# Token stages of a convolution and expert kernel: one image's statistics and power moved between the two images' transposes and DMAs

## The chip, the cores and the metric

The kernel runs on the 8 cores of one Trainium2 chip. Each core runs the same program on its own share of the batch. The metric is the device time of the slowest core in microseconds; the time before is the median of 3 runs.

## The reference

The input x is (256, 128, 32, 32): 256 images of 128 channels and 1024 positions. All is float32.

```python
x = x + conv_ref(ln_c(x), P, lam, gamma, beta)   # LN over channels; per channel a 32x32 product
                                                 # over rows; leaky ReLU; batch norm over all images
t = to_tokens(x)                                 # (B, 1024 tokens, 128)
t = t + ffn_ref(ln_t(t), gate_w, gate_b, w1, w2)
```

The part `ffn_ref` is a layer in which each of 64 experts chooses tokens:

```python
logits = einsum('bsd,ed->bse', x, gate_w) + gate_b
probs = softmax(logits, axis=1)                  # over the tokens of an image
vals, idx = top_k(probs.transpose(0, 2, 1), 8)   # 8 tokens for each expert
pooled = weighted sum of the 8 tokens            # (B, 64, 128)
h = gelu([pooled, 1] @ weight1[e]); out = [h, 1] @ weight2[e]
outputs[token] += out[e] * vals                  # added back at the chosen tokens
```

## The kernel before

A core owns 32 of the 256 images. The batch norm needs sums over all 256, so each core first walks the convolution over all of them (L482 to L502 on TensorE, L671 to L741 on ScalarE, L857 to L919 on DVE, L1029 to L1080 on POOL), which takes the first two thirds of the time. In the last chunks, its own images' results stay in `arena_g`.

Then come the token stages, `run_phase2` (L357). A step `step2(p)` exists for each engine, and each engine runs its own body in its written order; semaphores tie them together. There are 16 pairs of images, `NP` = 16. One step works on several pairs at once: `first` on pair p+2, `early` on pair p+1, `mid` on pair p, `late` on pair p-1, and `later` and `last_` on pairs before. The flags say whether such a pair exists. A pair has two images, written (q, 0) and (q, 1).

What happens to an image on its way through:

- `turn_y` (L928 to L933, DVE): a stream transpose of 128x1024, which puts the convolution's result into its natural order. It signals `ty_ready`.
- `scaled_y` (L748 to L752, ScalarE): the batch norm's scale and bias. Signals `t_ready`.
- `add` (L1098 to L1102, POOL): an accumulating DMA that adds the input image `own_x[n]` on top, 512 KB. Signals `x1_sum`. POOL itself issues it.
- `turn_x1` (L535 to L541, TensorE): eight 128x128 transposes into PSUM; waits for `x1_sum`.
- `copy_x1` (L754 to L759, ScalarE): copies that to SBUF; signals `tx_copied`.
- `stats` (L936 to L944, DVE): four batch-norm statistics instructions over the copied image; waits for `tx_copied`; signals `tx_stats`.
- `rstd` (L1088 to L1096, POOL): variance plus epsilon (L1092), then the power -0.5 (L1095); waits for `tx_stats`; signals `r_ready`.
- `logits` (L543 to L550, TensorE): the gate's product for both images of the pair.
- the product L958 (DVE), named `ls` after its output: logits times the power, for both images at once. It waits for `l_ready` and for `r_ready` of both images.
- L561 (TensorE) turns `ls`; L967 (DVE) takes the eight largest; L969 and L971 make the bias; L774 and L775 (ScalarE) are the exponential; L952 (DVE) marks the chosen ones by replacing matches; L1108 (POOL) subtracts; L586 (TensorE) turns the result; L979 (DVE) scales it; L573 (TensorE) pools the tokens.

The order before is, in a step, on DVE: match L952 (pair p-1), `ls` L958 (p), `turn_y` (p+2, 0), `turn_y` (p+2, 1), maximum L967 and the bias, `stats` (p+1, 0), `stats` (p+1, 1), product L979, reciprocal L982. On POOL: subtraction L1108, `add` (p+2, 0), `add` (p+2, 1), `rstd` (p+1, 0), `rstd` (p+1, 1). On ScalarE, which the change does not touch: `copy_x1` (p+1, 0), `scaled_y` (p+2, 0), `copy_x1` (p+1, 1), `scaled_y` (p+2, 1), exponential (p), and the pooled rows of older pairs. SyncE issues the stores of the match matrices (L406) and then the loads of the experts' weights (L417, L425), each on a condition of these steps or on a buffer that comes free.

After the token stages follow the experts: 16 groups of four, with weights streamed in, and then the sums into the output images.

Of the kernel before, what the change touches and what calls it, by code (L numbers as in the profile page):

```python
# [87 lines left out]
def wait_for(eng, semaphore, count):  # L88

    if count > 0:  # L90
        eng.wait_ge(semaphore, count)


def metaformer_program(nc, own_x, own_tiles, rest_tiles, conv_p, lam, gamma, beta, gate_w, gate_b,
# [4 lines left out]
    with ExitStack() as ctx:  # L99
# [114 lines left out]
        def slot(n):  # L214

            return spare if n == 0 else arena_g[:, (n - 1) * HW:n * HW]

        def y_of(n):
            return arena_g[:, n * HW:(n + 1) * HW]
# [613 lines left out]
        def _(dve):  # L833
# [91 lines left out]
            def wide(r):  # L925
                return r.unsqueeze(2).to_broadcast((P, 16, E))

            def turn_y(q, b):  # L928

                n = 2 * q + b  # L930
                wait_for(dve, ty_ready, n)
                dve.transpose(slot(n).rearrange("p (s a k) -> p a k s", a=WQ, k=KW),  # L932
                              y_of(n).rearrange("p (q a k) -> p a k q", k=KW, a=WQ)).then_inc(ty_ready, 1)  # L933

            def step2(p, first, early, mid, late, later, last_):
                def stats(q, b):  # L936
                    place = x1t[q % 4, b]
                    st = st2[b]
                    wait_for(dve, tx_copied, 2 * q + b + 1)
                    wait_for(dve, r_ready, 2 * q + b - 1)  # L940
                    for k in range(0, 8, 2):
                        last = dve.bn_stats(st[:, k:k + 2, :].rearrange("p k t -> p (k t)"),  # L942
                                            place[:, k:k + 2, :].rearrange("p k c -> p c k"))
                    last.then_inc(tx_stats, 1)  # L944

                if late:

                    wait_for(dve, e8_done, p)
                    wait_for(dve, mt_ready, p - 1)
                    wait_for(dve, m_out[(p - 1) % 2], 16 * ((p - 1) // 2))  # L950
                    dve.memset(small[:, 4:5], 0.0)
                    dve.match_replace(out=mm_[(p - 1) % 2], in_to_replace=ex8, in_values=ex, imm_value=0.0).then_inc(match_done, 1)  # L952
                if mid:

                    wait_for(dve, l_ready, p + 1)
                    wait_for(dve, r_ready, 2 * p + 2)
                    wait_for(dve, lt_ready, p)
                    dve.tensor_tensor(ls.rearrange("p k (b e) -> p (k b) e", e=E), psm, wide(r2[p % 3]), ALU.mult).then_inc(ls_done, 1)  # L958
                if first:
                    turn_y(p + 2, 0)  # L960
                    turn_y(p + 2, 1)
                if mid:

                    wait_for(dve, lt_ready, p + 1)
                    wait_for(dve, e8_done, p)
                    dve.memset(small[:, 4:5], 0.0)
                    dve.max(mx8, pslt).then_inc(max_done, 1)  # L967
                    wait_for(dve, max_done, p + 1)
                    dve.tensor_tensor(small[:, 0:1], mx8[:, 0:1], gate_b_col[:, :], ALU.add).then_inc(nb_step, 1)  # L969
                    wait_for(dve, nb_step, p + 1)  # L970
                    dve.tensor_tensor(small[:, 1:2], gate_b_col[:, :], small[:, 0:1], ALU.subtract).then_inc(nb_ready, 1)  # L971
                if early:
                    stats(p + 1, 0)
                    stats(p + 1, 1)
                if late:

                    wait_for(dve, mt_ready, p)
                    wait_for(dve, pool_ready, p - 1)
                    dve.tensor_tensor(mt.rearrange("p k (b e) -> p (k b) e", e=E), pst, wide(r2[(p - 1) % 3]), ALU.mult).then_inc(mt_taken, 1)  # L979
                if mid:  # L980
                    wait_for(dve, e_done, p + 1)
                    dve.reciprocal(inv[:, p:p + 1], small[:, 2:3]).then_inc(inv_ready, 1)  # L982


            dve.wait_ge(y_dve, quads_before(STEPS))
            dve.wait_ge(y_act, STEPS // 2)
            step2(-2, first=True, early=False, mid=False, late=False, later=False, last_=False)

            dve.wait_ge(bn_sum, 1)
# [10 lines left out]
            dve.wait_ge(bn_rs, 3)  # L1000
            dve.tensor_scalar(bn_b, bn[:, 4:5], -1.0, None, ALU.mult).then_inc(bn_step, 1)
            run_phase2(step2, -1)

            dve.wait_ge(pt_taken, NP)
# [16 lines left out]
        def _(pool):  # L1021
# [65 lines left out]
            def step2(p, first, early, mid, late, later, last_):  # L1087
                def rstd(q, b):  # L1088

                    wait_for(pool, mt_taken, q - 2)  # L1090
                    wait_for(pool, tx_stats, 2 * q + b + 1)
                    pool.tensor_scalar(var2[:, b, :], st2[b][:, :, 2], 1.0 / P, EPS_T,  # L1092
                                       ALU.mult, ALU.add).then_inc(v_ready, 1)
                    wait_for(pool, v_ready, 2 * q + b + 1)
                    pool.tensor_tensor(r2[q % 3].rearrange("p (k b) -> p b k", b=2)[:, b, :], var2[:, b, :],  # L1095
                                       neg_half[:, 0:8], ALU.pow).then_inc(r_ready, 1)  # L1096

                def add(q, b):  # L1098

                    n = 2 * q + b  # L1100
                    wait_for(pool, t_ready, n + 1)
                    pool.dma_start(slot(n), own_x[n, :, :], accum_op=ALU.add).then_inc(x1_sum[n % 4], 16)  # L1102

                if late:

                    wait_for(pool, match_done, p)
                    here = mm_[(p - 1) % 2]
                    pool.tensor_tensor(here, ex, here, ALU.subtract).then_inc(m_ready, 1)  # L1108
                if first:
                    add(p + 2, 0)  # L1110
                    add(p + 2, 1)
                if early:
                    rstd(p + 1, 0)
                    rstd(p + 1, 1)

            run_phase2(step2, -2)
            wait_summed(pool)
            pool.wait_ge(m_ready, NP)
# [42 lines left out]
```

## Time and profile before

| what | value |
|---|---|
| median of 3 runs | 1178.16 us (1176.61 to 1178.75) |
| profiled execution | 1189.52 us |
| busy share of DVE, ScalarE, POOL, TensorE | 77%, 64%, 62%, 54% |
| token stages on the slowest core | about 762 to 1000 us |

The spans of the eight cores in the profiled execution run from 1173.8 to the slowest core's. The page is of the slowest core. Times in the rows below are microseconds from the start of its span. In a list in order of time the columns are: start, duration, engine, line, operation, output and input by name, shapes, and how many instructions of that kind are merged in the row; in brackets stands how long the engine sat idle before it, and what released it.

### The profile page before, as it was taken

The numbers are of one execution on the slowest core, as the hardware profiler recorded it, in microseconds if no ns is written. First come the engines' busy times: TensorE is split into PE (matmuls) and PEld (weight loads), VectorE is DVE, ScalarE is ACT, GpSimd is POOL, SyncE is SP. The second block draws the span as 40 slices with busy tenths as digits, with TensorE's granted clock in tenths as the row PEclk, the third lists the DMA queues.
The fourth block names the chain that finished last, engine by engine and source line by source line (L and its number), as shares of the span: only waits on it lengthen the run. The fifth ranks groups of instructions, "written<-read, shape, count | busy, mean of one in ns | idle before, by whom it ended". The sixth has DMA issues, their size and how long they took to land.

```text
span 1188.0 us, 48958 instructions; the slowest of 8 cores (1173.8 to 1188.0 us)
## 1 busy us (share of the span) xinstructions
PE 645.0 (54%) x19593; PEld 489.9 (41%) x19593; DVE 912.8 (77%) x2084; ACT 760.5 (64%) x1560; POOL 734.1 (62%) x1745
## 2 busy tenths in 40 slices
PE   0054545555545554655544565556776775767372
PEld 0043434444434433433433444446666674434221
DVE  4788898999999999989988896658999983111084
ACT  2588888989988988977978898534554552000010
POOL 3798887998888888878878795136566552000000
PEclk9998555555555555555555555567888889797797
DMA  9975484375476366365264430055565557999999
GB/s 225 321 214 160 151 264 173 140 285 194 140 242 212 130 234 215 113 247 187 103 253 176 145 146 4 3 103 112 125 128 122 126 108 233 302 306 312 284 316 338
DMA packets 70126, 225.50 MB, mean 190 GB/s; under 512 B 4300, under 2 KB 8268, under 8 KB 69772
## 3 DMA queue, kind: packets, MB, share of 16 engines
q1 hardware_dynamic: 58156, 187.77, 47.4%
q0 software_dynamic: 4608, 16.78, 8.2%
q10 hardware_dynamic: 7136, 17.83, 4.5%
q8 instruction: 155, 2.54, 0.9%
q14 instruction: 71, 0.58, 0.2%
HBM read 196.15 MB, written 26.08 MB: 187 GB/s over the span
## 4 chain that ended last, share of the span: by engine, by line
issue 28%; PE 23%; POOL 14%; ACT 11%; DMA 10%; DVE 9%; ACTq 1%; SPq 1%; DVEq 0%; POOLq 0%
PE ps L497 17%; DMA arena_w<-weight 7%; POOL arena_g L1052 7%; ACT arena_g L719 6%; POOL arena_w L1095 3%; DMA arena_g<-rest_tiles 2%; ACT arena_w L685 2%; DVE arena_s L864 2%; PE ps L658 2%; DVE arena_g L932 1%; DVE arena_g L1018 1%; PE ps L561 1%; DVE arena_w L967 1%; PE ps L540 1%; DVE arena_s L893 1%
## 5 line engine op out<-in xcount | busy, mean ns | idle before, releaser
L497 PE MATMUL ps<-arena_g,arena_w 32*32 32x128 f32 x16384 | 376.7, 410 | 330.1 <-issue 271.7
L497 PEld LDWEIGHTS ps<-arena_g,arena_w 32*32 32x32 f32 x16384 | 290.6, 135 | 415.9 <-issue 388.8
L1052 POOL TENSOR_SCALAR arena_g<-arena_w,arena_s 128x128 f32<-128x128 f32 x538 | 236.3, 464 | 7.5 <-POOL arena_s L1044 7.5
L1052 POOL TENSOR_SCALAR arena_g<-arena_g,arena_s 128x128 f32<-128x128 f32 x538 | 237.9, 466 | 4.1 <-POOL arena_s L1044 4.1
L893 DVE BATCH_NORM_STATS2 arena_s<-arena_w 128x6 f32<-128x512 f32 x392 | 239.9, 671 | 0.2 <-issue 0.2
L685 ACT ACTIVATE arena_w<-ps 128x2048 f32<-128x2048 f32 x112 | 185.2, 1653 | 74.6 <-PE ps L497 71.8
L864 DVE BATCH_NORM_STATS2 arena_s<-arena_w 128x6 f32<-128x256 f32 x512 | 169.7, 408 | 10.5 <-DMA arena_w<-rest_tiles 10.5
L864 DVE BATCH_NORM_STATS2 arena_s<-arena_g 128x6 f32<-128x256 f32 x512 | 169.7, 408 | 8.7 <-DMA arena_g<-rest_tiles 8.5
L719 ACT ACTIVATE arena_g<-arena_w,arena_s 128x128 f32<-128x128 f32 x418 | 167.7, 485 | 7.1 <-POOL arena_s L1044 7.0
L719 ACT ACTIVATE arena_g<-arena_g,arena_s 128x128 f32<-128x128 f32 x418 | 167.8, 485 | 5.7 <-POOL arena_s L1044 5.7
L1102 POOL DMA_DIRECT2D arena_g<-own_x x31 | 27.6, 891 | 77.4 <-ACT arena_g L752 75.5
L759 ACT ACTIVATE arena_w<-ps 128x1024 f32<-128x1024 f32 x32 | 32.7, 1022 | 63.0 <-PE ps L540 63.0
L813 ACT ACTIVATE arena_s<-ps 128x512 f32<-128x512 f32 x16 | 9.6, 598 | 90.9 <-PE ps L614 90.9
L1014 DVE COPY arena_w<-ps 128x128 f32<-128x128 f32 x16 | 4.7, 292 | 80.9 <-PE ps L634 76.6
L932 DVE STREAM_TRANSPOSE arena_g<-arena_g 128x1024 f32<-128x1024 f32 x31 | 65.1, 2099 | 1.7
L872 DVE RECIPROCAL arena_s<-arena_s 128x32 f32<-128x32 f32 x64 | 22.3, 348 | 55.8 <-ACT arena_s L668 55.4
L540 PE MATMUL ps<-ident,arena_g 128*128 128x128 f32 x248 | 45.5, 345 | 28.2 <-DMA arena_g<-own_x 18.2
L752 ACT ACTIVATE arena_g<-arena_g,bn 128x1024 f32<-128x1024 f32 x31 | 38.4, 1239 | 35.0 <-DVE arena_g L932 34.4
L1095 POOL TENSOR_TENSOR arena_w<-arena_w,neg_half 128x8 f32<-128x8 f32 x32 | 52.9, 1653 | 4.7
L1034 POOL TENSOR_SCALAR arena_s<-arena_s 128x32 f32<-128x32 f32 x64 | 14.6, 228 | 65.0 <-DVE arena_s L872 61.5
L540 PEld LDWEIGHTS ps<-ident,arena_g 128*128 128x128 f32 x248 | 39.0, 183 | 30.2 <-issue 30.2
L942 DVE BATCH_NORM_STATS2 arena_w<-arena_w 128x6 f32<-128x256 f32 x128 | 44.3, 419 | 8.4 <-ACT arena_w L759 8.1
(130 smaller groups left out, 1030.6 us busy)
## 6 DMA issues: line engine op xcount, KB each, us to landing
arena_g<-rest_tiles SPq DMA_DIRECT2D x28, 2048.0 KB, 15.1
arena_w<-rest_tiles SPq DMA_DIRECT2D x27, 2048.0 KB, 9.9
arena_w<-weight SPq DMA_DIRECT2D x32, 1024.0 KB, 14.1
arena_g<-own_x POOLq DMA_DIRECT2D x31, 512.0 KB, 5.9
out<-arena_g ACTq DMA_DIRECT2D x31, 512.0 KB, 14.2
arena_w<-own_tiles SPq DMA_DIRECT2D x4, 2048.0 KB, 8.8
arena_g<-own_tiles SPq DMA_DIRECT2D x4, 2048.0 KB, 12.3
m_scratch<-arena_w SPq DMA_DIRECT2D x16, 512.0 KB, 2.6
```

What stands on the lines that cost most here:

```text
L497: last = pe.matmul(half[S * j:S * j + S, w * 512 + b * COLS:w * 512 + (b + 1) * COLS], pw[rows, j * QUADS + q, :], z[g % 2][rows, :, :, (4 ...
L540: last = pe.transpose(psx[b][:, k, :], slot(2 * q + b)[:, k * P:k * P + P], ident[:, :])
L685: act.activation(evicted(m)[:, :, 0:cut_at], half[:, :, 0:cut_at], ACT.Prelu, alpha=NEG_SLOPE).then_inc(v_done, 1)
L719: last = act.activation(home(n)[:, k, :, :], raw(n)[:, k, :, :], ACT.Identity, bias=ln_nmr[i][:, s:s + 1], scale=ln_r[i][:, s:s + 1])
L752: act.activation(here, here, ACT.Identity, bias=bn_b, scale=bn_a).then_inc(t_ready, 1)
L759: act.activation(x1t[q % 4, b].rearrange("p k c -> p (k c)"), psx[b], ACT.Copy).then_inc(tx_copied, 1)
L864: last = dve.bn_stats(st[:, s:s + 2, :].rearrange("p k t -> p (k t)"), raw(GI * u + b)[:, k:k + 2, :, :].rearrange("p k q j -> p q j k"))
L893: dve.bn_stats(y_st[g % 2][:, t, b, :, :].rearrange("p h t -> p (h t)"), src).then_inc(y_dve, 1)
L932: dve.transpose(slot(n).rearrange("p (s a k) -> p a k s", a=WQ, k=KW), y_of(n).rearrange("p (q a k) -> p a k q", k=KW, a=WQ)).then_inc(ty_ ...
L942: last = dve.bn_stats(st[:, k:k + 2, :].rearrange("p k t -> p (k t)"), place[:, k:k + 2, :].rearrange("p k c -> p c k"))
L1052: last = pool.tensor_scalar(home(n)[:, k, :, :], raw(n)[:, k, :, :], ln_r[i][:, s:s + 1], ln_nmr[i][:, s:s + 1], ALU.mult, ALU.add)
L1095: pool.tensor_tensor(r2[q % 3].rearrange("p (k b) -> p b k", b=2)[:, b, :], var2[:, b, :], neg_half[:, 0:8], ALU.pow).then_inc(r_ready, 1)
```

## The change

On DVE, the four statistics of image (p+1, 0) move from behind the maximum to between the two transposes of pair p+2. On POOL, `rstd` (p+1, 0) moves from behind the second accumulating DMA to between the two. No instruction is added or taken out, and no wait is changed in itself.

```diff
--- before.py
+++ after.py
@@ -958,6 +958,9 @@
                     dve.tensor_tensor(ls.rearrange("p k (b e) -> p (k b) e", e=E), psm, wide(r2[p % 3]), ALU.mult).then_inc(ls_done, 1)
                 if first:
                     turn_y(p + 2, 0)
+                if early:
+                    stats(p + 1, 0)
+                if first:
                     turn_y(p + 2, 1)
                 if mid:
 
@@ -970,7 +973,6 @@
                     wait_for(dve, nb_step, p + 1)
                     dve.tensor_tensor(small[:, 1:2], gate_b_col[:, :], small[:, 0:1], ALU.subtract).then_inc(nb_ready, 1)
                 if early:
-                    stats(p + 1, 0)
                     stats(p + 1, 1)
                 if late:
 
@@ -1108,9 +1110,11 @@
                     pool.tensor_tensor(here, ex, here, ALU.subtract).then_inc(m_ready, 1)
                 if first:
                     add(p + 2, 0)
+                if early:
+                    rstd(p + 1, 0)
+                if first:
                     add(p + 2, 1)
                 if early:
-                    rstd(p + 1, 0)
                     rstd(p + 1, 1)
 
             run_phase2(step2, -2)
```

## Rows read from the trace of the kernel before

**Rows 1.** The head of the page: span and cores.
```profile
span 1188.0 us, 48958 instructions; the slowest of 8 cores (1173.8 to 1188.0 us)
```

**Rows 2.** DVE in order of time: the product ls of steps 1 and 14.
```profile
802.68 1.22 DVE L958 TENSOR_TENSOR arena_w<-ps,arena_w 128x1024 f32<-128x1024 f32 x1 [1.49 <-POOL arena_w L1095]
...
971.45 1.23 DVE L958 TENSOR_TENSOR arena_w<-ps,arena_w 128x1024 f32<-128x1024 f32 x1 [0.59 <-POOL arena_w L1095]
```

**Rows 3.** Waits of DVE, 790 to 975 us: total us, times, longest us.
```profile
DVE arena_w L958 <- POOL arena_w L1095: 15.2, 15, 5.1
```

**Rows 4.** DVE in order of time: one step (906.57) and the next ls.
```profile
906.57 1.22 DVE L958 TENSOR_TENSOR arena_w<-ps,arena_w 128x1024 f32<-128x1024 f32 x1 [0.60 <-POOL arena_w L1095]
907.71 4.31 DVE L932 STREAM_TRANSPOSE arena_g<-arena_g 128x1024 f32<-128x1024 f32 x2
911.91 1.25 DVE L967 MAX8 arena_w<-ps 128x8 f32<-128x1024 f32 x1
...
913.70 2.77 DVE L942 BATCH_NORM_STATS2 arena_w<-arena_w 128x6 f32<-128x256 f32 x8
...
919.60 1.23 DVE L958 TENSOR_TENSOR arena_w<-ps,arena_w 128x1024 f32<-128x1024 f32 x1 [0.73 <-POOL arena_w L1095]
```

**Rows 5.** POOL in order of time: the same step, and the DMA before it.
```profile
898.75 0.93 POOL L1102 DMA_DIRECT2D arena_g<-own_x  x1 [3.00 <-ACT arena_g L752]
...
911.69 0.93 POOL L1102 DMA_DIRECT2D arena_g<-own_x  x1 [2.97 <-ACT arena_g L752]
914.55 0.87 POOL L1102 DMA_DIRECT2D arena_g<-own_x  x1 [1.93 <-ACT arena_g L752]
...
915.79 1.66 POOL L1095 TENSOR_TENSOR arena_w<-arena_w,neg_half 128x8 f32<-128x8 f32 x1
...
917.79 1.64 POOL L1095 TENSOR_TENSOR arena_w<-arena_w,neg_half 128x8 f32<-128x8 f32 x1
```

**Rows 6.** DVE and POOL in the step before: statistics and power.
```profile
900.82 2.75 DVE L942 BATCH_NORM_STATS2 arena_w<-arena_w 128x6 f32<-128x256 f32 x8
...
902.76 1.67 POOL L1095 TENSOR_TENSOR arena_w<-arena_w,neg_half 128x8 f32<-128x8 f32 x1
```

**Rows 7.** ScalarE in the step of 906.57: second scaling and exponential.
```profile
912.77 1.23 ACT L752 ACTIVATE arena_g<-arena_g,bn 128x1024 f32<-128x1024 f32 x1
...
913.90 1.10 ACT L774 ACTIVATE arena_w<-ps,arena_w 128x1024 f32<-128x1024 f32 x1
```

**Rows 8.** TensorE's two turns of that step; all accumulating DMAs, issue to landing.
```profile
905.30 1.94 PE L540 MATMUL ps<-ident,arena_g 128*128 128x128 f32 x8 [3.24 <-DMA arena_g<-own_x]
...
909.78 1.86 PE L540 MATMUL ps<-ident,arena_g 128*128 128x128 f32 x8
...
DMA to landing us min/median/max: 5.4/5.9/7.3
```

**Rows 9.** ScalarE and DVE in step 14: second copy, statistics.
```profile
976.72 1.02 ACT L759 ACTIVATE arena_w<-ps 128x1024 f32<-128x1024 f32 x1 [3.71 <-PE ps L540]
976.85 2.85 DVE L942 BATCH_NORM_STATS2 arena_w<-arena_w 128x6 f32<-128x256 f32 x8
```

**Rows 10.** Step -1 in order of time, and the ls behind it.
```profile
780.43 1.43 DVE L942 BATCH_NORM_STATS2 arena_w<-arena_w 128x6 f32<-128x256 f32 x4 [6.79 <-ACT arena_w L759]
782.00 0.86 POOL L1102 DMA_DIRECT2D arena_g<-own_x  x1 [8.50 <-ACT arena_g L752]
783.01 1.23 ACT L752 ACTIVATE arena_g<-arena_g,bn 128x1024 f32<-128x1024 f32 x1
...
789.79 1.23 DVE L958 TENSOR_TENSOR arena_w<-ps,arena_w 128x1024 f32<-128x1024 f32 x1 [5.15 <-POOL arena_w L1095]
```

**Rows 11.** DVE and POOL ahead of step -1: both transposes, first DMA issue.
```profile
769.46 4.19 DVE L932 STREAM_TRANSPOSE arena_g<-arena_g 128x1024 f32<-128x1024 f32 x2
771.53 1.07 POOL L1102 DMA_DIRECT2D arena_w<-own_x  x1 [2.88 <-ACT arena_w L752]
```

**Rows 12.** The chain behind the token stages: start us, us, what.
```profile
999.43 15.32 DMA arena_w<-weight
```

## The prediction

> **What bounds the kernel now.** I read four views: the spans of the cores, the waits of VectorE (DVE) in the token stages, the order of time of each engine there, and the chain behind them. The profiled execution took 1189.52 us on the host's count, its slowest core spans 1188.0 us [rows 1]; the median of the runs is 1178.16 us, 11.4 us less. I work out a difference from the profile and take it off the median.
>
> In the token stages one step carries two images. Its start is the L958 product on DVE ("ls"). The rows of ls begin at 802.68 for step 1 and 971.45 for step 14 [rows 2]: 168.77 us over 13 steps, 12.98 us each. What ends last before ls is POOL's power at L1095: DVE waits for it 15 times, 15.2 us in all, 5.1 us of it once [rows 3]. The one long wait is before step 0 and 1.49 us are before step 1 [rows 2]; what is left for the others is about 8.6 us, some 0.6 to 0.8 each (0.60 and 0.73 in the two shown) [rows 4]. So DVE alone would be ready after about 12.98 - 0.65 = 12.33 us. POOL leads by only two thirds of a microsecond, and that is the most that a cure of POOL can give per step.
>
> Why is POOL late? Put T = 906.57, the start of ls. The two transposes run from T+1.14 to T+5.45, 4.31 us together; the maximum (L967) starts at T+5.34; the eight statistics at T+7.13 for 2.77 us, then the product L979 and the match [rows 4]. POOL starts the second accumulating DMA at T+7.98, the first power at T+9.22, the second at T+11.22 and ends it at T+12.86, 0.17 us before the next ls [rows 5]. Both powers (1.66 and 1.64 us, with 0.34 us between them for the small operation L1092) thus stand behind both DMAs and behind the first image's statistics, which DVE makes only after its two transposes and the maximum. In the other kind of step the first power follows from the statistics: eight of them take 2.75 us from 900.82, so four are done at 902.2, and the power starts at 902.76, 0.56 us later [rows 6]. That is the same delay by another road.
>
> **The change in a steady step.** No instruction is added or removed, only places in DVE's and POOL's order.
>
> DVE: four statistics, half of 2.77 = 1.39 us, go between the transposes. First transpose T+1.14 to about T+3.28; statistics to T+4.68; second transpose to T+6.83 (it was T+5.45); maximum from T+6.73; the second image's statistics from T+8.52 to T+9.91. The end is where it was, so L979 and the match behind it do not move, and DVE is ready for the next ls at T+12.33.
>
> POOL: the first DMA is issued at T+5.12 as before, since ScalarE's scaling waits only for the first transpose [rows 5]. From the issue of a DMA to the start of a power behind it there are 915.79 - 914.55 = 1.24 us [rows 5]. So the first power runs T+6.36 to T+8.02, in time that POOL spent idle. ScalarE's scaling of the second image, 1.23 us, starts after the second transpose at about T+6.9 and ends at T+8.15; POOL begins its DMA 0.55 us after such an end (914.00 to 914.55) [rows 5, 7]: T+8.70. POOL is free by then. The second power needs that DMA plus 1.24 us (T+9.94), and the statistics of T+9.91 plus 0.56 us [rows 6]: T+10.47. It ends at T+12.11, and ls could start at T+12.28. DVE's T+12.33 is later. So DVE becomes the bound, with POOL less than a tenth of a microsecond ahead of it. For the new place of the statistics' wait I allow 0.05 us. Its bounds are -0.05 us, since the second transpose no longer follows directly on the first, whose signal it waits for, and 0.65 us, where DVE would be as late as POOL is now. Period 12.38 us, gain 0.60 us x 13 = 7.8 us.
>
> **The new wait and what queues behind it.** stats(p+1, 0) waits for copy_x1(p+1, 0) at L759; behind it on DVE stand the second transpose, the maximum, everything. The copy waits for TensorE's turn, and that for the first accumulating DMA, issued in the step before. That DMA was issued at 898.75 and the turn started at 905.30: 6.55 us; median over all 5.9, longest 7.3 [rows 5, 8]. The turn takes 1.94 us in that row, the copy 1.02 us [rows 8, 9]; with 0.2 us between, the copy ends at T+5.12+6.55+3.2 = T+14.87, or 2.5 us after the new ls; DVE asks at 3.28. Hidden by 0.8 us; by the longest landing it is just bare. ScalarE's first scaling stands behind the same copy and wants to start at the same time; the same slack holds for it.
>
> The second DMA is issued 0.7 us later. It is taken from POOL's own queue behind the first; its image is turned at 909.78, T+3.21 of the next step [rows 8], which is T+15.6. With 5.9 us it lands at T+14.6, with 7.3 at T+16.0: hidden but for 0.4 us at the worst, and there the copy behind it has slack of its own until the second transpose ends.
>
> The exponential follows the maximum: it started at 913.90 (T+7.33), took 1.10 us [rows 7], and moves by the statistics' 1.39 us to T+8.72 to 9.82. DVE wants it only for the reciprocal and the match, which stand behind L979, and L979 begins behind the statistics at T+9.91 at the earliest. Hidden by over 1 us. The first power now runs beside the second transpose, where no row shows one; in the nearest, power beside statistics, eight statistics take 2.75 and 2.77 us, against 2 x 1.43 where POOL was idle [rows 4, 6, 10]. I take 0, with -0.1 and 0.1 us as bounds.
>
> **A rule against it.** The DMA issue at T+5.12 now falls wholly into the second transpose. Before, one issue ran from 771.53 for 1.07 us, wholly inside the pair of transposes of 769.46 to 773.65, where those of a steady step take 0.87 to 0.93 us [rows 11]. So it may take up to 0.2 us longer, in idle time of POOL. By that row the sum stays as it is. The Trainium skill (SBUF — State Buffer, "Who interferes with whom") says that a DVE instruction in a 2-port mode shuts GpSimd fully out of the shared port pair until it ends. Were the transpose such an instruction, the issue would stand until it is over, which would give about the time of rival B; the row of 771.53 does not agree.
>
> **The ends of the stage.** Step -1: the first image's statistics run from 780.43 for 1.43 us, waiting for the copy [rows 10]. Its second transpose, long done before (by 773.65), now comes behind them: 781.86 to 783.97. The scaling that started at 783.01 starts at 784.07, ends at 785.30, and the DMA issue follows at 785.85. But the first power runs after the DMA issue of 782.00, from 783.24 to 784.90. The second power: 785.85+1.24 = 787.09 to 788.75; ls(0) at 788.9 instead of 789.79: 0.9 us gained. Step 0: 802.68 - 789.79 = 12.89 us, DVE idle 1.49 us; now POOL's T+12.28 bounds: 0.6 us gained. Step 14 has no transposes. The first statistics fall into the wait for TensorE ahead of the maximum. The second start after the copy of 976.72 (1.02 us) at 977.84 and end at 979.27, against 976.85 + 2.85 = 979.70 now [rows 9]: 0.4 us, and POOL's part with one power left gives as much or more; I take 0.6. Steps from 15 on are unchanged.
>
> **Sum.** 0.9 + 0.6 + 7.8 + 0.6 = 9.9 us. Does it reach the end? The chain goes on from the last pooling to a weight load at 999.43 of 15.32 us [rows 12], whose issue waits for these same steps; loads chain on from there by buffers. All of it moves forward as one. 1189.5 - 9.9 = 1179.6 for the profiled execution, 1178.2 - 9.9 = 1168.3 us for the median.
>
> **Rivals.**
> A. POOL stays last, or small losses eat half. For it: POOL's T+12.28 and DVE's 12.33 lie so close that 0.2 us anywhere (a longer DMA issue, a late copy) shows. The period is then 12.65, the gain 4.3 + 1.5 + 0.6 us: about 1172 us.
> B. The first DMA's issue is held until the second transpose ends, T+6.83 instead of T+5.12. First power then to T+9.7, second DMA T+9.7, second power to T+12.6; and the DMA lands 1.7 us later, so the first statistics wait. With 6.55 us of landing the copy ends at T+16.6; against period + 3.28 the wait w solves 12.33 + w + 3.28 + w = 16.6, w = 0.5, period 12.8 to 12.85. Gain 2 to 4 us, less if landing is slower: 1175 to 1178, about no change. Against it: the row of 771.53. The rule of the Trainium skill named above (SBUF — State Buffer, "Who interferes with whom") would act in this way.
> C. Slower. DVE in its order blocks at stats(p+1, 0), on a landing that grows. With a landing of L the same equation gives w = (L - 7.3)/2; to be slower than before, w must pass 0.65 us, so L over 8.6 us in every step, where the longest of all is 7.3 [rows 8]. At L = 9.5 the period is 13.4: 13 x 0.45 less 2 us, 4 us slower, 1182. Against it: the change takes the two DMAs of a pair 0.7 us further apart, which gives the first more of the queue, not less.
> D. It does not do what it says: the weight loads hide the gain. They are issued on conditions of these steps, so I see no cover.
>
> **Chances.** Forecast 0.70 (its own range 1166 to 1171), A 0.15, B and D together 0.08, C 0.05, more gain than forecast 0.02. What a measurement tells from no change is 0.2%, 2.4 us: faster 0.88 (the forecast, A, more gain, and 0.01 of B), within 0.06 (most of B and D), slower 0.06 (C and 0.01 of B). The range, down to a gain of 14 us for what the runs scatter (1176.61 to 1178.75), up into B: 1164.5 to 1175.0.
>
> **What would show it.** The interval of ls near 12.4 us; no wait of ls on L1095, or one under 0.1 us; powers apart, the first ending before the second DMA issue; L759 never as releaser of L942 in steady steps. Wrong would be: a transpose that L942 makes late by waiting for the copy; a DMA issue above 1.1 us; a landing above 8 us; L958 still waiting 0.3 us or more on POOL.

## The result, and the profile after

The median is 1164.46 us (1161.33 to 1164.96, 4 runs) against 1177.65 us for the kernel before, run beside it: 13.2 us less, a ratio of 0.9879 with a 95% interval of 0.9864 to 0.9894. Forecast were 1168.3 us, range 1164.5 to 1175.0. The direction and the order of events held; the gain was a third larger than the sum said, and the time fell just out of the range, by 0.04 us. Two later sets of runs gave 0.9866 and 0.9863, by their medians 16.6 and 15.0 us less than the kernel before beside them. So it is not by chance that the gain passed the forecast; that it passed the end of the range by so little is.

First the head of the page, and then the rows of ls (the product at L958 that starts a step) in steps 1 and 14 on the slowest core of the changed kernel (start, duration, engine, line, operation). They answer to [rows 1] and [rows 2].

```profile
span 1159.7 us, 48958 instructions; the slowest of 8 cores (1147.4 to 1159.7 us)
...
792.65 1.22 DVE L958 TENSOR_TENSOR arena_w<-ps,arena_w 128x1024 f32<-128x1024 f32 x1
...
949.00 1.22 DVE L958 TENSOR_TENSOR arena_w<-ps,arena_w 128x1024 f32<-128x1024 f32 x1
```

156.35 us over 13 steps: the period is 12.03 us where it was 12.98 [rows 2] and where 12.38 was forecast. The profiled execution is 28.2 us shorter than the one of before, but 8.6 us of that are the convolution, which the change doesn't touch: it ended that much earlier on this core in this run (the first transpose of the token stages starts at 753.32 against 761.91). From that transpose to the ls of step 15 it is 14.3 us less (220.7 and 206.4 us), and 14.9 in the mean of the eight cores. That is the change's part. The 5.35 us that are left lie behind that ls, where the changed kernel took 200.05 us here, but 201.5 and 201.9 in two later profiles, against 205.4 before. No run shows that they come from the change. The medians show 13.2, 16.6 and 15.0 us in the three sets of runs.

DVE's waits in the token stages of the changed kernel (785 to 962 us; total us, times, longest). They answer to [rows 3]:

```profile
DVE arena_w L942 <- ACT arena_w L759: 1.7, 2, 1.4
DVE inv L984 <- ACT arena_w L774: 1.2, 1, 1.2
DVE arena_w L969 <- PE ps L561: 0.7, 1, 0.7
```

The 15.2 us of ls waiting on POOL are gone from the list. What stands there now are single waits in steps 0 and 14. One step of DVE and POOL in order of time, to be laid beside [rows 4, 5]; here T = 840.69:

```profile
840.69 1.23 DVE L958 TENSOR_TENSOR arena_w<-ps,arena_w 128x1024 f32<-128x1024 f32 x1
...
841.83 2.08 DVE L932 STREAM_TRANSPOSE arena_g<-arena_g 128x1024 f32<-128x1024 f32 x1
...
843.83 1.38 DVE L942 BATCH_NORM_STATS2 arena_w<-arena_w 128x6 f32<-128x256 f32 x4
...
845.13 2.01 DVE L932 STREAM_TRANSPOSE arena_g<-arena_g 128x1024 f32<-128x1024 f32 x1
845.79 0.93 POOL L1104 DMA_DIRECT2D arena_g<-own_x  x1 [2.53 <-ACT arena_g L752]
...
847.07 1.22 DVE L970 MAX8 arena_w<-ps 128x8 f32<-128x1024 f32 x1
...
847.12 1.66 POOL L1097 TENSOR_TENSOR arena_w<-arena_w,neg_half 128x8 f32<-128x8 f32 x1
...
848.83 1.43 DVE L942 BATCH_NORM_STATS2 arena_w<-arena_w 128x6 f32<-128x256 f32 x4
...
849.03 0.92 POOL L1104 DMA_DIRECT2D arena_g<-own_x  x1 [0.24 <-issue]
...
850.17 1.21 DVE L981 TENSOR_TENSOR arena_w<-ps,arena_w 128x1024 f32<-128x1024 f32 x1
...
850.77 1.68 POOL L1097 TENSOR_TENSOR arena_w<-arena_w,neg_half 128x8 f32<-128x8 f32 x1
...
851.45 1.22 DVE L952 MATCH_REPLACE8 arena_w<-arena_w 128x1024 f32<-128x1024 f32 x1
...
852.62 1.23 DVE L958 TENSOR_TENSOR arena_w<-ps,arena_w 128x1024 f32<-128x1024 f32 x1
```

Three things are to be seen. The first power (T+6.43 to T+8.09) lies in POOL's former idle time, where T+6.36 was forecast, and is over when the second DMA is issued (T+8.34). The first DMA is issued at T+5.10, and that takes 0.93 us inside the second transpose, no longer than before. And DVE is faster than the sum had it: statistics at T+3.14, second transpose at T+4.44, maximum at T+6.38, second statistics at T+8.14, where 3.28, 4.68, 6.73 and 8.52 were forecast.

### The profile page after: what moved, and what is told of

Read it like the earlier page. It is cut to its first block, busy times and chain, and to the rows that moved or that the text cites. A ratio compares the mean times of both kernels' runs of the same rounds, so it can differ in the third digit from the quotient of the medians.

```text
span 1159.7 us, 48958 instructions; the slowest of 8 cores (1147.4 to 1159.7 us)
## 1 busy us (share of the span) xinstructions
PE 640.2 (55%) x19593; PEld 485.2 (42%) x19593; DVE 907.6 (78%) x2084; ACT 762.3 (66%) x1560; POOL 740.5 (64%) x1745
## 4 chain that ended last, share of the span: by engine, by line
POOL 31%; issue 21%; PE 15%; DVE 11%; DMA 11%; ACT 7%; ACTq 1%; SPq 1%; DVEq 0%; POOLq 0%
POOL arena_g L1054 23%; PE ps L497 9%; DMA arena_w<-weight 6%; ACT arena_g L719 3%; DVE arena_g L932 3%; DMA arena_g<-rest_tiles 3%; PE ps L658 2%; DVE arena_w L942 1%; DVE arena_s L864 1%; DVE arena_g L1020 1%; DVE arena_w L970 1%; ACT arena_w L685 1%; POOL arena_w L1097 1%; ACTq L805 1%; DVE arena_w L952 1%
## 5 line engine op out<-in xcount | busy, mean ns | idle before, releaser
L540 PE MATMUL ps<-ident,arena_g 128*128 128x128 f32 x248 | 41.9, 325 | 30.7 <-DMA arena_g<-own_x 20.4
L942 DVE BATCH_NORM_STATS2 arena_w<-arena_w 128x6 f32<-128x256 f32 x128 | 45.4, 421 | 11.1 <-ACT arena_w L759 10.8
L658 PE MATMUL ps<-arena_w 64*128 64x512 f32 x128 | 33.9, 652 | 28.1 <-ACT arena_w L827 22.4
L540 PEld LDWEIGHTS ps<-ident,arena_g 128*128 128x128 f32 x248 | 35.6, 171 | 33.0 <-issue 32.7
```

The costliest lines, as they stand in the source:

```text
L540: last = pe.transpose(psx[b][:, k, :], slot(2 * q + b)[:, k * P:k * P + P], ident[:, :])
L658: last = pe.matmul(sum_of(2 * p + b)[:, h * 512:h * 512 + 512], oe[p % 2][b * E:b * E + E, :], m4[p % M_RING][b * E:b * E + E, h * 512:h * ...
```

## The experiments

**Each half alone.** Did the two halves need each other, or did one bring the gain? First, only DVE's order is changed:

```diff
-                    turn_y(p + 2, 1)
+                if early:
+                    stats(p + 1, 0)
+                if first:
+                    turn_y(p + 2, 1)
...
-                    stats(p + 1, 0)
                     stats(p + 1, 1)
```

> DVE's new order with POOL's old one (both DMAs, then both powers). Theory (the two halves need each other, since POOL's two powers of 1.66 us still stand behind the second DMA, and that DMA now comes later, at T+8.4 as in the changed kernel instead of T+7.98): first power from T+9.64, second ends T+13.3, ls at T+13.45. Period 13.4 instead of 12.98 us, about 6 to 7 us slower than before, 1184 us; ls waits on POOL some 1.4 us in each step. Rival (DVE's shorter own sum is what gave the gain, POOL's order matters little): period 12.0 to 12.4, 1165 to 1170 us.

Measured: ratio to before 1.0049 (1.0028 to 1.007), by that ratio 5.8 us slower than the kernel before beside it (1184.21 us). Period 13.45 to 13.46 us on all eight cores; 13.45 was expected. POOL and DVE in one step of this kernel:

```profile
845.09 0.93 POOL L1104 DMA_DIRECT2D arena_g<-own_x  x1 [2.96 <-ACT arena_g L752]
848.40 0.86 POOL L1104 DMA_DIRECT2D arena_g<-own_x  x1 [2.38 <-ACT arena_g L752]
...
849.65 1.67 POOL L1097 TENSOR_TENSOR arena_w<-arena_w,neg_half 128x8 f32<-128x8 f32 x1
...
851.64 1.64 POOL L1097 TENSOR_TENSOR arena_w<-arena_w,neg_half 128x8 f32<-128x8 f32 x1
...
853.46 1.22 DVE L958 TENSOR_TENSOR arena_w<-ps,arena_w 128x1024 f32<-128x1024 f32 x1 [1.44 <-POOL arena_w L1097]
```

Both powers stand behind the second DMA, and that one is later, since its transpose is. The statistics of the first image were ready before it, but POOL takes them only behind it.

Then only POOL's order:

```diff
                     add(p + 2, 0)
+                if early:
+                    rstd(p + 1, 0)
+                if first:
                     add(p + 2, 1)
                 if early:
-                    rstd(p + 1, 0)
                     rstd(p + 1, 1)
```

> POOL's new order with DVE's old one. Theory: the first power waits for statistics that end only at T+8.5, runs T+9.0 to T+10.7, and the second DMA now stands behind it: T+10.8; second power T+12.0 to T+13.7, ls at T+13.85. Period 13.8 to 13.9 us, 11 to 13 us slower than before, about 1190 us. Rival (POOL's order alone takes a power off the chain): period below 12.9, faster than before.

Measured: ratio 1.0091 (1.006 to 1.0121), by it 10.8 us slower; period 13.86 to 13.89 us on the cores. In this trace POOL sits idle until the statistics come, and the second DMA is held behind the power:

```profile
842.71 2.76 DVE L942 BATCH_NORM_STATS2 arena_w<-arena_w 128x6 f32<-128x256 f32 x8
...
844.31 0.19 POOL L1092 TENSOR_SCALAR arena_w<-arena_w 128x8 f32<-128x8 f32 x1 [2.73 <-DVE arena_w L942]
...
844.65 1.66 POOL L1095 TENSOR_TENSOR arena_w<-arena_w,neg_half 128x8 f32<-128x8 f32 x1
...
846.28 0.91 POOL L1102 DMA_DIRECT2D arena_g<-own_x  x1
```

So either half by itself makes the kernel slower, by little but beyond its interval, and both together make it faster. The same account of who stands behind whom, with DVE's start times from the profile after, had given both periods to within 0.05 us.

**Where the forecast's missing third came from.** In the kernel before, the pair of transposes takes 4.22 us from the start of the first to the start of the maximum (mean of the steady steps; 4.20 in [rows 4]). In the changed kernel the two distances that replace it (first transpose to statistics, second transpose to maximum) are 2.01 and 1.99 us, 4.00 together. The second transpose writes into the place that the first has read, so it waits on a semaphore that the first raises at its end. Theory A: that wait on DVE's own work costs about 0.22 us, and the statistics in between hide it. Theory B: two transposes in a row are slow by kind. To tell them apart, I put such a wait at another place of the changed kernel:

```diff
                     turn_y(p + 2, 0)
+                if first and early:
+                    wait_for(dve, ty_ready, 2 * (p + 2) + 1)
                 if early:
                     stats(p + 1, 0)
```

> The changed kernel plus one wait: DVE waits for its own first transpose to have ended before the first image's statistics. Nothing else waits longer. Theory A (in the kernel before, about 0.22 us per step was lost because the second transpose waits on DVE for the end of the first, while an instruction without such a wait starts in the drain of the one before): the loss comes back at another place, the distance from transpose to statistics grows from 2.01 to about 2.2 us, period 12.03 to 12.23, about 2.5 to 3 us above the changed kernel (1167 us). Theory B (two transposes in a row are slow by kind, the wait costs nothing): distance 2.01 and period 12.03 us stay, 1164 us.

Measured: ratio 0.9898 (0.9856 to 0.9939), and period 12.38 to 12.47 us over the cores. DVE's waits (780 to 960 us) and the place in one step:

```profile
DVE arena_w L942 <- DVE arena_g L932: 3.4, 14, 0.2
...
841.76 2.09 DVE L932 STREAM_TRANSPOSE arena_g<-arena_g 128x1024 f32<-128x1024 f32 x1
...
844.09 1.43 DVE L942 BATCH_NORM_STATS2 arena_w<-arena_w 128x6 f32<-128x256 f32 x4 [0.24 <-DVE arena_g L932]
```

The distance from transpose to statistics is 2.33 us where it was 2.00: 0.24 us idle, and the 0.09 us by which the statistics otherwise start ahead of the transpose's recorded end. So the wait costs 0.33 us here, more than the 0.2 us expected, and theory B cannot give it. Another 0.04 us lies between the statistics and the second transpose (1.35 us for 1.31). Together they are what the period grew by on six of the cores (12.38 to 12.42 us). On the two others, this one among them, L983 waited once 0.8 to 0.9 us for TensorE. In that step of this core TensorE waited 1.24 us for a DMA that landed late (7.41 us), and then its pooling (L573) took 3.68 us where it took 1.97 in the next step: from 844.4 to 849.9 the granted clock was 0.50, the lower of its two levels. Nothing was changed there; it shows how near landings and TensorE's clock lie to the path.

The other way round, the wait was taken out of the kernel before, with its order kept. Each transpose now writes two places down; the second image gets a scratch area for its place, so its output is wrong, and the work is the same. (Two waits of the second image alone are left out below.)

```diff
+        spare_b = arena_s[:, 0:HW]
...
-            return spare if n == 0 else arena_g[:, (n - 1) * HW:n * HW]
+            if n < 2:
+                return (spare, spare_b)[n]
+            return arena_g[:, (n - 2) * HW:(n - 1) * HW]
...
-                wait_for(dve, ty_ready, n)
+                wait_for(dve, ty_ready, 2 * q)
```

> The kernel before with its order untouched, but each transpose writes two image places further down instead of one, so that the second of a pair depends on the pair before and not on the first transpose. (One image's place is a scratch area that the experts overwrite: that image's output is not computed rightly, the work is the same.) Theory A: the two transposes in a row lose no time, the pair takes 2.01 + 2.1 us instead of 4.31 and DVE reaches the product L979 at T+9.63 instead of T+9.85; POOL stays the bound, so the period falls by 0 to 0.2 us only, 12.8 to 12.95, 1175 to 1177 us. Theory B: pair 4.31 us, period 12.98 us, time of the kernel before.

Measured: ratio 0.9975 (0.9951 to 0.9999), by it 3.0 us less; period 12.79 to 12.86 us. DVE in one step:

```profile
850.41 4.11 DVE L939 STREAM_TRANSPOSE arena_g<-arena_g 128x1024 f32<-128x1024 f32 x2
854.40 1.25 DVE L974 MAX8 arena_w<-ps 128x8 f32<-128x1024 f32 x1
```

It is 3.99 us from the first transpose to the maximum, 3.96 in the mean: two transposes in a row are not slow when the second has no wait. 0.26 us come back, and 0.17 us of it reach the period, because POOL is still last. Of the 0.26 us, 0.21 lie between the starts of the two transposes (2.20 and 1.99 us). Theory A holds in both directions. The mirror test, the same places in the changed order:

> The changed order with transposes that do not depend on one another within a pair (as in the earlier run on the order before; one image's output is not right). Theory (the change already hides that wait behind the statistics): nothing is left to gain, distances of 2.01, 1.31 and 1.99 us and a period of 12.0 us as in the changed kernel. Rival (part of the wait remains): period 11.9 us or less.

A single run gave 1166.9 us, a period of 11.99 to 12.07 us and distances of 2.04, 1.31 and 2.00 us. Nothing is left to gain, as the theory has it.

**Who is last now?** The forecast had DVE last by 0.05 us and POOL hidden. In the step above the two meet: POOL's power ends at 852.45 and ls starts 0.17 us later, which is just the distance at which ls follows the power in the kernel before. So I left the small POOL operation out for the second image of each pair, whose values are then wrong (further lines of the edit are left out):

```diff
+                    var = st2[b][:, :, 2]
+                    if b == 0:
                         pool.tensor_scalar(var2[:, b, :], st2[b][:, :, 2], 1.0 / P, EPS_T,
                                            ALU.mult, ALU.add).then_inc(v_ready, 1)
...
```

> The changed kernel without the small POOL operation (variance plus epsilon) for the second image of each pair: POOL's last power starts about 0.3 us earlier. (The second image's rows are scaled wrongly; the timing of all else stays.) Theory A (DVE's own work is the bound, as forecast, and POOL's power is hidden by it): period stays 12.03 us, match to ls stays 1.17 us. Theory B (POOL is still last, by some hundredths): match to ls falls to the 1.12 us seen in the last step, where POOL is 0.1 us early; period 11.98 us. Theory C (POOL is the only bound): period 11.7 us.

```profile
843.67 1.67 POOL L1100 TENSOR_TENSOR arena_w<-arena_w,neg_half 128x8 f32<-128x8 f32 x1 [0.46 <-DVE arena_w L942]
...
844.71 1.21 DVE L952 MATCH_REPLACE8 arena_w<-arena_w 128x1024 f32<-128x1024 f32 x1
...
845.83 1.21 DVE L958 TENSOR_TENSOR arena_w<-ps,arena_w 128x1024 f32<-128x1024 f32 x1
```

From match to ls it is 1.12 us here, 1.13 in the mean, where the changed kernel has 1.17; the period on this core is 11.96 us. (On two cores it stayed at 12.02 and 12.03, where one late copy made the statistics wait 0.6 and 0.8 us; the distance is the surer measure. The time of this single run, 1171.3 us, can't show so little.) POOL was last by 0.04 us, as theory B has it, and DVE is last as soon as POOL gives way. To shorten one of them alone gains little. What both have in common is DVE's work from ls to the second image's statistics.

**A version from that.** If the common part is what counts, one small DVE instruction less in it must show in full. The bias of the exponential was made in two, and is now made in one:

```diff
-                    dve.tensor_tensor(small[:, 0:1], mx8[:, 0:1], gate_b_col[:, :], ALU.add).then_inc(nb_step, 1)
-                    wait_for(dve, nb_step, p + 1)
-                    dve.tensor_tensor(small[:, 1:2], gate_b_col[:, :], small[:, 0:1], ALU.subtract).then_inc(nb_ready, 1)
+                    dve.tensor_scalar(small[:, 1:2], mx8[:, 0:1], -1.0, None, ALU.mult).then_inc(nb_ready, 1)
```

The changed kernel ran beside it, in two sets of runs:

> The changed kernel once more, as measure for the others of this call. All theories: period of ls 12.03 us, ratio to the kernel before 0.986 to 0.990.

> The changed kernel with one small DVE instruction less: the exponential's bias is made as minus the maximum in one instruction instead of adding the gate's bias to the maximum and taking it off again. Theory (the loop is DVE from ls to the second image's statistics, after which DVE's own rest and POOL's power end within 0.05 us of each other): all behind the maximum moves up by the 0.27 us between those two instructions, for POOL and DVE alike; period 11.76 us, 15 steps x 0.27 = 4 us below the changed kernel, ratio to before 0.984 or lower. Rival (ScalarE's scaling and the second DMA, which stand behind the second transpose and not behind the maximum, set the second power): period 12.03 us, no change.

> The changed kernel with more rounds, as measure for the next: ratio to the kernel before 0.986 to 0.989, period 12.0 us.

> The changed kernel with one small instruction less on DVE, with more rounds. The first run had a period of 11.79 us against 12.01 us: 0.22 us x 15 steps = 3.3 us. Theory: that reaches the end, ratio 0.0025 to 0.003 under the changed kernel's. Rival: the experts' weight loads or TensorE take it back, and the two ratios agree within 0.001.

Measured: the changed kernel 0.9866 (0.9845 to 0.9887) and 0.9863 (0.984 to 0.9886), period 12.00 to 12.10 us; the shorter bias 0.9844 (0.9822 to 0.9866) and 0.9844 (0.982 to 0.9867), period 11.74 to 11.90 us. By the medians it is 2.3 and 1.9 us less than the changed kernel beside it (1164.78 and 1167.09; 1159.47 and 1161.38). Both sets point the same way, but the intervals overlap: the step in the trace is shown, its size in the time is not settled. It fell short of the 4 us, and of the ratio step of 0.0025 to 0.003 that the second set was to show. In the first run the distance from the second statistics to L979 grows from 1.34 to 1.39 us, with a row like this on DVE:

```profile
850.42 1.22 DVE L979 TENSOR_TENSOR arena_w<-ps,arena_w 128x1024 f32<-128x1024 f32 x1 [0.18 <-PE ps L586]
```

TensorE, which was hidden, comes to the surface in single steps. The traces of the eight cores show how much that is. On the three cores of both runs where DVE never waited for L586 or for a copy, the period is 11.75 to 11.77 us, so there nearly all of the 0.27 us came. On the others it is 11.72 to 11.78 us once their few waits for L586 (0.1 to 1.8 us each) and for late copies are taken off. In every step with a wait for L586, TensorE's pooling at L573 took 2.5 to 3.7 us for 1.97, as in the step of this row (the second row below is of the next step):

```profile
845.94 3.17 PE L573 MATMUL ps<-arena_w 128*64 128x128 f32 x32
...
856.22 1.97 PE L573 MATMUL ps<-arena_w 128*64 128x128 f32 x32
```

The granted clock was 0.50 from 842.4 to 848.0 and 1.00 beside the second row: the lower and the upper of TensorE's two levels. In the steps with a wait of 0.4 us and more a DMA had landed late as well (6.7 to 7.6 us after its issue). In the mean of the cores the token stages gained 3.1 and 3.2 us of the expected 4; these waits, less those of the changed kernel beside it, are 0.4 and 0.8 us a core. The medians show 2.3 and 1.9 us, which the scatter of the runs does not tell from that.

## Why the prediction was right or wrong, point by point

- **What bounds before, and what a cure of POOL gives.** Right in kind: the 0.6 to 0.8 us of ls waiting on POOL went away but for 0.04. The whole was 0.74 us and not 0.65. The listed idle counts from the match's recorded end, but an unhindered ls starts 1.12 us after the match's start, 0.09 us ahead of that end (match to ls: 1.87 us in the mean before, 1.13 without POOL).
- **DVE's own sum in a steady step.** This is the step that failed: "DVE is ready for the next ls at T+12.33", with a bound of only -0.05 us for the second transpose no longer following the first. DVE's own sum measured 11.95 to 11.98 us where neither POOL nor a copy held it, and the period 12.03. Of the 0.35 us between the forecast 12.38 and 12.03, 0.22 us is the second transpose's wait on DVE's own first one, which the statistics now cover, and 0.09 us is the idle time above. The 0.05 us allowed for the new place were not needed, and some hundredths each way, POOL's 0.04 among them, nearly cancel. The term was named and taken as nearly nothing, though it is worth four times its bound. With 0.35 us x 13 = 4.6 us more, the sum of 9.9 us becomes 14.5; the stage gave 14.3.
- **POOL's part.** The first power and both DMA issues stand where they were forecast, but for DVE's share (second DMA T+8.34 for T+8.70). The second power was forecast to end at T+12.11 and ended at T+11.76, since it follows from the statistics. That DVE would be last was wrong by 0.04 us, and of no weight.
- **The new wait on the copy.** Hidden, as forecast, and as barely as the prediction said. In one step of the changed kernel the copy was late:

```profile
888.81 1.74 PE L540 MATMUL ps<-ident,arena_g 128*128 128x128 f32 x8 [3.79 <-DMA arena_g<-own_x]
889.76 2.08 DVE L932 STREAM_TRANSPOSE arena_g<-arena_g 128x1024 f32<-128x1024 f32 x1
890.76 1.03 ACT L759 ACTIVATE arena_w<-ps 128x1024 f32<-128x1024 f32 x1 [3.04 <-PE ps L540]
891.95 1.43 DVE L942 BATCH_NORM_STATS2 arena_w<-arena_w 128x6 f32<-128x256 f32 x4
```

  The turn was late for a DMA, the copy ended at 891.79, and the statistics started 2.19 us after the transpose, not 2.01: 0.18 us, in one of 13 steps. The landings themselves were 5.4/5.6/7.5 us (least, median, longest), against [rows 8].
- **The exponential.** It moved as forecast, and no steady step waits for it.
- **The ends.** Step -1 gave 0.8 us for 0.9, step 0 gave 0.64 for 0.6, step 14 gave 0.42 for 0.6. There the copy, not POOL, held DVE (1.4 us of the waits above).
- **Through to the end.** Right: the three sets of medians (13.2, 16.6, 15.0 us) give back what the token stages gained (14.3 us here, 14.9 in the mean of the cores), so the weight loads hid nothing, and rival D fell.
- **Rivals.** A, a half lost, did not happen. B fell with the 0.93 us issue inside the transpose: the row of 771.53 [rows 11] had told it. C showed as those 0.18 us on this core; in the two later profiles the statistics waited once for a copy, 0.2 to 0.9 us, on five of sixteen cores.
- **The range.** Its lower end was built from the scatter of the runs and not from the uncertain term of DVE's sum. The row of 4.31 us for the pair against two distances of 2.0 us would have bounded that term at 0.3 us and not at 0.05; by this estimate the lower end lies 13 x 0.25 = 3.3 us lower, near 1161.

## What to carry to other kernels

Two orders, one on each of two engines that feed each other, can be worth something only together: here each alone cost 6 and 11 us, and both gave 13. When work is moved between two instructions of one engine, ask whether the second waits for the first; filler between them hides that wait, and it is part of the gain. Count an engine's own time from start to start of neighbouring instructions, not as period minus listed idle.

## What the runs showed of the hardware

A semaphore wait of DVE on its own instruction before costs time: 0.21 to 0.22 us between two transposes of 128x1024, 0.33 us between such a transpose and statistics; 0.26 us returned when the wait was taken out between transposes. Why it costs more ahead of the statistics, no run here shows. Without it, the next instruction starts about 0.1 us before the recorded end of the one in front (2.00 us from start to start, with a duration of 2.08). The Trainium skill (VectorE: DVE Perf Modes, "The DRAIN you can't avoid") reports that a semaphore after each of eight copies cost nothing over one after the last. No run here repeats that with copies; here every transpose signals in both kernels, and the loss comes with the wait. The section's sentence that the next operation "does not start until the 8-stage pipe empties" fits the distance of 2.20 us with the wait, about 0.1 us beyond the recorded end of the first, and its remark that one that is not held starts earlier fits the 1.99 us without.

An accumulating DMA is issued by POOL 0.54 to 0.56 us after the end of ScalarE's scaling that it waits for, in 29 of 32 cases. The first takes 0.63 to 0.64 us, and the 11th and the 27th take 0.83 to 0.84, in the kernel before, the changed one and the one with DVE's order alone, on every core. Why at these two, 16 apart, no run here shows.
